# Two transformer blocks with 160 experts: gate products of the expert loop in scaled fp16 parts

**Profiler page.** How to read it: one execution, slowest core, us unless ns; L and a number is a source line. 1 busy time by engine, 2 the same in 40 slices (tenths; PEclk the granted TensorE clock), 3 DMA queues, 4 the chain that set the end, 5 groups by cost and what they waited for, 6 DMA issues and landing times.

```text
span 844.3 us, 15948 instructions
## 1 busy us (share of the span) xinstructions
PE 797.9 (94%) x4516; PEld 517.6 (61%) x4516; DVE 704.0 (83%) x1533; ACT 698.1 (83%) x1173; POOL 22.6 (3%) x39
## 2 busy tenths in 40 slices
PE   6688999999999799989999999999999999999997
PEld 3422222222222198858888888888888888888885
DVE  7879675366668848759999999999999999999997
ACT  4788999999999756778888888888888888888886
POOL 1700000000000000000000000000000000000000
PEclk9889999999999989999999999999999999999999
DMA  4000000000000000069888878888878888788883
GB/s 124 1 1 1 1 2 2 1 1 1 2 1 1 1 1 14 32 160 215 207 202 203 209 200 204 207 202 200 208 203 199 205 205 205 203 203 207 201 205 90
DMA packets 66777, 99.82 MB, mean 118 GB/s; under 512 B 29398, under 2 KB 45942, under 8 KB 66742
## 3 DMA queue, kind: packets, MB, share of 16 engines
q1 hardware_dynamic: 66742, 99.37, 48.2%
HBM read 96.98 MB, written 2.36 MB: 118 GB/s over the span
## 4 chain that ended last, share of the span: by engine, by line
PE 73%; DVE 12%; ACT 8%; issue 4%; DVEq 1%; DMA 0%; ACTq 0%
PE PS L1528 9%; PE PS L1530 9%; PE PS L1521 9%; PE PS L1522 9%; PE PS L1523 9%; PE PS L1529 9%; ACT E L446 6%; PE PS L1200 6%; PE PS L1186 2%; PE PS L1249 2%; PE PS L1152 2%; PE PS L1337 1%; PE PS L1500 1%; PE PS L1503 1%; PE PS L1327 1%
## 5 line engine op out<-in xcount | busy, mean ns | idle before, releaser
L598 ACT ACTIVATE SI<-PS 128x512 f32<-128x512 f32 x320 | 191.7, 599 | 78.2 <-PE PS L1523 66.8
L446 ACT ACTIVATE E<-PS 128x1536 f32<-128x1536 f32 x171 | 233.8, 1517 | 12.5 <-PE PS L1186 12.0
L1088 DVE TENSOR_TENSOR HM<-SI,CWB 128x512 f32<-128x512 f32 x320 | 221.4, 692 | 18.6 <-ACT SI L598 0.7
L1093 DVE TENSOR_TENSOR HLo<-HM,HH 128x512 fp32r<-128x512 f32 x320 | 219.0, 684 | 0.1
L393 ACT ACTIVATE HH<-HM 128x512 fp32r<-128x512 f32 x320 | 199.6, 624 | 0.6 <-DVE HM L1088 0.6
L1200 PE MATMUL PS<-E,VS 128*32 128x512 f32 x1024 | 135.7, 610 | 2.5 <-ACT E L446 1.3
L1521 PE MATMUL PS<-XH,wgH 128*128 128x512 f32 x320 | 133.2, 416 | 0.0
L1528 PE MATMUL PS<-HH,wdH 128*128 128x512 f32 x320 | 128.1, 400 | 0.9 <-DVE HLo L1093 0.9
L1530 PE MATMUL PS<-HH,wdL 128*128 128x512 f32 x320 | 126.4, 395 | 0.0
L1523 PE MATMUL PS<-XH,wgL 128*128 128x512 f32 x320 | 126.3, 395 | 0.0
L1522 PE MATMUL PS<-XL,wgH 128*128 128x512 f32 x320 | 126.2, 394 | 0.0
(11 more groups left out here) (232 smaller groups left out, 837.8 us busy)
## 6 DMA issues: line engine op xcount, KB each, us to landing
CWB<-combine_weights SPq DMA_DIRECT2D x320, 256.0 KB, 4.0
wg_raw<-in_L_ffn_w_gate_dram SPq DMA_DIRECT2D x80, 64.0 KB, 4.0
wd_raw<-in_L_ffn_w_down_dram SPq DMA_DIRECT2D x80, 64.0 KB, 3.6
X<-in_L_attn_x_dram SPq DMA_DIRECT2D x4, 256.0 KB, 4.0
combine_weights<-CWT SPq DMA_DIRECT2D x2, 512.0 KB, 2.9
out_dram<-X SPq DMA_DIRECT2D x4, 256.0 KB, 2.8
combine_weights<-CWT SPq DMA_DIRECT2D x2, 128.0 KB, 3.7
qkvw_raw<-in_L_attn_qkv_w_dram SPq DMA_DIRECT2D x1, 192.0 KB, 3.3
```

Source lines behind the costliest of these rows:

```text
L446: nc.scalar.activation(E[:, g % RING, 0:w, :], PS[:, 3 * (g % 2):3 * (g % 2) + w, :], ACT.Exp, scale=SCALE0).then_inc(S["exp_act"], 1)
L598: nc.scalar.activation(SI[:, slot % 2, :], bank(4 + slot % 2), ACT.Silu).then_inc(S["s_act"], 1)
L1088: TT(HM[:, slot % 4, :], SI[:, slot % 2, :], CWB[:, q, half, CH * c:CH * c + CH], ALU.mult)\
L1093: TT(HLo[:, slot % 4, :], HM[:, slot % 4, :], HH[:, slot % 4, :].bitcast(F32), ALU.subtract)\
```

**Old kernel.**

| what | value |
|---|---|
| time, median of 3 | 845.63 us |
| the profiled execution: time, span | 846.12 us, 844.3 us |
| busy in the span: PE, PEld, DVE, ACT | 797.9, 517.6, 704.0, 698.1 us |
| 100 to 200 us (first attention): PE, DVE, ACT | 94.70, 59.16, 96.10 us of 100 |
| 600 to 700 us (expert loop): PE, DVE, ACT | 100.00, 96.10, 83.00 us of 100, 450 matmuls, granted clock 1.00 |
| 500 to 700 us: weight parts on DVE (wgL, wdL) | 283 and 279 ns each, once per pair |
| idle of ACT ahead of the exponentials (L446) | 12.5 us over 171 |

**Reference program.**

```python
probs = sigmoid(x @ router_w.T + expert_bias)
top_w, top_idx = top_k(probs, 8)
combine = zeros((T, 160)).at[arange(T)[:, None], top_idx].set(2.5 * top_w / (sum(top_w) + 1e-9))
h1 = silu(einsum('th,eih->eti', x, w_gate))        # 160 experts, 64 x 128 each
h1w = h1 * combine.T[:, :, None]
routed = einsum('eti,ehi->th', h1w, w_down)
```

**Change tried.** Only the gate products change their form. The input is kept in a second pair of parts, fp16 of the input times 2^12 and its remainder; the gate weights' rows are multiplied by a power of two, split into fp16 parts, and Silu multiplies by the inverse factor. The factors come from the rows' maxima: the gate weights are loaded once more, ten blocks of 8 pairs, during the first attention, where VectorE reduces each block. The router and the shared expert keep the fp32r parts. In the loop ScalarE scales the raw weights before the transposes, which, with the making of the parts, stand one step later in the pair.

```diff
+        gsc = sb("gsc", [P, NP + 1, 2], F32)
+        now = sb("now", [P, 2, 2], F32)
+        gmax = sb("gmax", [P, NP], F32)
...
-        wgH = sb("wgH", [P, 2, P], F32R, ph1)
-        wgL = sb("wgL", [P, 2, P], F32R, ph1)
+        wgH = sb("wgH", [P, 2, P], F16, ph1)
+        wgL = sb("wgL", [P, 2, P], F16, ph1)
...
+            sp.wait_ge(S["k4_dve"], NB)
+            for k in range(NSCAN):
+                if k >= 2:
+                    sp.wait_ge(S["scan_dve"], k - 1)
+                sp.dma_start(SC[k % 2], eg_v[SCAN * k:SCAN * k + SCAN].rearrange("j p h -> p j h"))\
+                  .then_inc(S[f"scan{k % 2}"], 16)
...
-                copy(XH[:, CH * g:CH * g + CH], bank(2)).then_inc(S["xH_act"], 1)
+                copy(XH[:, CH * g:CH * g + CH], bank(2))
+                nc.scalar.activation(XH16[:, CH * g:CH * g + CH], bank(2), ACT.Copy, scale=X_SCALE).then_inc(S["x16_act"], 1)
...
+            def gate_scale(up, q, loaded):
+
+                act.wait_ge(S[f"wgl{q}"], loaded)
+                nc.scalar.activation(wg_raw[:, q, :], wg_raw[:, q, :], ACT.Copy, scale=up).then_inc(S["gs_act"], 1)
+
...
-                nc.scalar.activation(SI[:, slot % 2, :], bank(4 + slot % 2), ACT.Silu).then_inc(S["s_act"], 1)
+                nc.scalar.activation(SI[:, slot % 2, :], bank(4 + slot % 2), ACT.Silu,
+                                     scale=now[:, (slot // NC + 1) % 2, 1:2]).then_inc(S["s_act"], 1)
...
-                    if s % NC == 0 and not (last and q == 1):
+                    if s % NC == 0 and not last:
+                        gate_scale(now[:, q, 0:1], q, i * 16 + 32)
+                    if s % NC == 1 and not (last and q == 1):
...
+            def scan_gate(k):
+                dve.wait_ge(S[f"scan{k % 2}"], 16 * (k // 2 + 1))
+                nc.vector.tensor_reduce(gmax[:, SCAN * k:SCAN * k + SCAN], SC[k % 2], AX.X, ALU.max,
+                                        apply_absolute_value=True).then_inc(S["scan_dve"], 1)
...
+                STT(XL16[:, c], bank(2), X_SCALE, XH16[:, c], ALU.mult, ALU.subtract).then_inc(S["x16_dve"], 1)
...
+            def next_scale(row, q):
+
+                nc.vector.tensor_copy(now[:, q, :], gsc[:, bass.ds(row, 1), :].rearrange("p o c -> p (o c)"))
...
+                        if s % NC == NC - 1 and not last:
+                            next_scale(i * 2 + (s // NC + 3), (s // NC + 1) % 2)
...
-                MM(o, wgH[:, q, :], XH[:, c], start=True, stop=False)
-                MM(o, wgH[:, q, :], XL[:, c], start=False, stop=False)
-                MM(o, wgL[:, q, :], XH[:, c], start=False, stop=True).then_inc(S["g_pe"], 1)
+                MM(o, wgH[:, q, :], XH16[:, c], start=True, stop=False)
+                MM(o, wgH[:, q, :], XL16[:, c], start=False, stop=False)
+                MM(o, wgL[:, q, :], XH16[:, c], start=False, stop=True).then_inc(S["g_pe"], 1)
...
-                    if c == 0 and not (last and q == 1):
-                        weights_T(None if last else q, 1 - q, (i * 16 + 32, i * 16 + 16 * (1 + q)), q)
+                    if c == 1 and not (last and q == 1):
+                        weights_T(None if last else q, 1 - q, (i * 2 + (3 + q), i * 16 + 16 * (1 + q)), q)
```

More of the change, by code:

```diff
@@ L54, in two_block_layer_kernel @@
     EPS = 1e-5
+    X_SCALE = 2.0 ** 12
+    TOP_EXP, MIN_EXP = 14, 27
+    SCAN = 8
+    NSCAN = NP // SCAN
     assert D == P and T % CH == 0 and P < NE <= 2 * P and 2 * INTER == P and HD1 * H1 == P
@@ L144, in two_block_layer_kernel @@
         aoT = sb("aoT", [P, 2, P], F32, ph0)
+        scan = sb("scan", [P, SCAN, D], F32, ph0)
         QKb = sb("QKb", [P, GT * 32, HD0], F32, ph0)
@@ L147, in two_block_layer_kernel @@
         QK = [QK0[:, :, :], QKb[:, :, :], QK1[:, 0], QK1[:, 1]]
+        SC = [QKb[:, :, :].rearrange("p h d -> p (h d)").rearrange("p (j h) -> p j h", h=D), scan[:, :, :]]
         XQ, XQT = Hn, HT
@@ L154, in two_block_layer_kernel @@
         XL = sb("XL", [P, T], F32R, ph1)
+        XH16 = sb("XH16", [P, T], F16, ph1)
+        XL16 = sb("XL16", [P, T], F16, ph1)
         EK = sb("EK", [P, B, N], F32, ph1)
@@ L191, in two_block_layer_kernel @@
             "ffT_pe ffT_act ff_pe x1_dve "
-            "w2T_pe w2T_act xT_pe xH_act xL_dve h1_pe h1_act rt_pe pr_act cp_dve ct_pe ct_act "
+            "w2T_pe w2T_act xT_pe xL_dve x16_act x16_dve scan0 scan1 scan_dve gsc_dve gs_act h1_pe h1_act rt_pe pr_act cp_dve ct_pe ct_act "
             "k_pe km_dve ek_act q_pe q_act v_pe v_act ekT_pe ekT_act cx_pe cx_dve mix_pe mix_dve "
@@ L602, in high @@
                 copy(HH[:, slot % 4, :], HM[:, slot % 4, :]).then_inc(S["hi_act"], 1)
+            act.wait_ge(S["gsc_dve"], 1)
+            gate_scale(gsc[:, 0, 0:1], 0, 16)
+            gate_scale(gsc[:, 1, 0:1], 1, 16)
             w_high(1, ((wgH, 0), (wdH, 1)), (0, 0), 0)
@@ L827, in quantise_hidden, with gate_scales @@
                 dve.drain()
+            def scan_gate(k):
+                dve.wait_ge(S[f"scan{k % 2}"], 16 * (k // 2 + 1))
+                nc.vector.tensor_reduce(gmax[:, SCAN * k:SCAN * k + SCAN], SC[k % 2], AX.X, ALU.max,
+                                        apply_absolute_value=True).then_inc(S["scan_dve"], 1)
+            def gate_scales():
+                e = gmax[:, :].bitcast(I32)
+                up, back = gsc[:, 0:NP, 0].bitcast(I32), gsc[:, 1:NP + 1, 1].bitcast(I32)
+                dve.drain()
+                TS(e, e, 23, None, ALU.logical_shift_right)
+                dve.drain()
+                TS(e, e, MIN_EXP, None, ALU.max)
+                dve.drain()
+                nc.vector.memset(gsc[:, :, :], 0.0)
+                dve.drain()
+                TS(up, e, -1, 254 + TOP_EXP, ALU.mult, ALU.add)
+                TS(back, e, -(TOP_EXP + 12), None, ALU.add)
+                dve.drain()
+                TS(up, up, 23, None, ALU.logical_shift_left)
+                TS(back, back, 23, None, ALU.logical_shift_left).then_inc(S["gsc_dve"], 1)
             def residual():
@@ L912, in _ @@
             inputs_T(2)
+            scan_gate(0)
             gate_out(6)
@@ L915, in _ @@
             gate_out(7)
+            scan_gate(1)
             output(7)
             hidden(6)
+            scan_gate(2)
             quantise_hidden(2, 1)
@@ L920, in _ @@
             quantise_hidden(3, 1)
+            scan_gate(3)
             second_queries(2)
@@ L924, in _ @@
             quantise_hidden(4, 1)
+            scan_gate(4)
             gate_out(8)
             hidden(7)
+            scan_gate(5)
             quantise_hidden(5, 1)
@@ L929, in _ @@
             output(9)
+            scan_gate(6)
             inputs_T(3)
@@ L933, in _ @@
             hidden(9)
+            scan_gate(7)
             divide(8)
             gate_out(10)
+            scan_gate(8)
             gate_out(11)
@@ L938, in _ @@
             hidden(10)
+            scan_gate(9)
             quantise_hidden(6, 1)
             gate_out(12)
+            gate_scales()
             divide(9)
@@ L990, in x_low @@
             def x_low(g):
-                dve.wait_ge(S["xH_act"], g + 1)
+                dve.wait_ge(S["x16_act"], g + 1)
                 c = slice(CH * g, CH * g + CH)
                 TT(XL[:, c], bank(2), XH[:, c].bitcast(F32), ALU.subtract).then_inc(S["xL_dve"], 1)
+                STT(XL16[:, c], bank(2), X_SCALE, XH16[:, c], ALU.mult, ALU.subtract).then_inc(S["x16_dve"], 1)
             def choose(r):
@@ L1077, in w_low @@
                 for dst, hi, at in what:
-                    last = TT(dst[:, q[at], :], bank(6 + at_bank)[:, P * at:P * at + P], hi[:, q[at], :].bitcast(F32),
-                              ALU.subtract)
+                    last = TT(dst[:, q[at], :], bank(6 + at_bank)[:, P * at:P * at + P], hi, ALU.subtract)
                 last.then_inc(S["wgl_dve"], 1)
@@ L1094, in low, with gate_hi, down_hi @@
                     .then_inc(S["lo_dve"], 1)
-            w_low(1, ((wgL, wgH, 0), (wdL, wdH, 1)), (0, 0), 0)
-            w_low(2, ((wgL, wgH, 0),), (1, 1), 1)
+            def gate_hi(q):
+                return wgH[:, q, :]
+            def down_hi(q):
+                return wdH[:, q, :].bitcast(F32)
+            def next_scale(row, q):
+                nc.vector.tensor_copy(now[:, q, :], gsc[:, bass.ds(row, 1), :].rearrange("p o c -> p (o c)"))
+            next_scale(1, 1)
+            next_scale(2, 0)
+            w_low(1, ((wgL, gate_hi(0), 0), (wdL, down_hi(0), 1)), (0, 0), 0)
+            w_low(2, ((wgL, gate_hi(1), 0),), (1, 1), 1)
             weigh(0, 0, 32)
@@ L1110, in expert_steps @@
                     q = s // NC
-                    if s % NC == 0 and not (last and q == 1):
-                        what = ((wdL, wdH, 1),) if last else ((wgL, wgH, 0), (wdL, wdH, 1))
+                    if s % NC == 1 and not (last and q == 1):
+                        down_part = (wdL, down_hi(1 - q), 1)
+                        what = (down_part,) if last else ((wgL, gate_hi(q), 0), down_part)
```

(12 more changed lines are left out.)

**Outcome.** Change in run time: -0.34%.

The kernel after took 843.87 us (median) beside 847.18 us for the kernel before: ratio 0.9966, 95% interval 0.9958 to 0.9974, so 2 to 4 us faster. The prediction had been 836 us against 845.63 us, or 9.6 us faster.

A forecast was written before the change was run, and what follows sets the result against it. TensorE was taken to set the expert loop's pace. From 845.6 us, 14.5 came off for the loop and 5 were added (3 for input groups and first weights, 2 for scans): 836 us, 8 in 10 between 825 and 850.

The forecast's parts named there:

- The loop is bound by TensorE, and fp16 matmuls start closer together: Expert loop: TensorE sets the pace; matmuls of 512 fp16 columns start 0.217 us apart, fp32r ones 0.232 us.
- 14.5 us off the loop: Expert loop: 0.015 us less on each of 960 matmuls, 14 to 15 us in all, entered as 14.5.
- ScalarE's and VectorE's new work in the loop fits under TensorE: Expert loop: per pair a 128x128 scaling on ScalarE, a tiny VectorE copy and perhaps longer Silu fit under TensorE's time.
- Ten scans cost 2 us, since VectorE is 59% busy there: First attention: ten row-maximum scans of about 1.2 us on VectorE cost 2 us, as TensorE's side work waits in order.
- The slower way that the prediction named: Loop gains nothing, fp16 matmuls also 0.232 us apart; scans stall exponentials about 1 us each, plus 3 us: about 858 us.
- 3 us for input groups and entry: Before the loop: a ScalarE pass of about 0.5 us ahead of HT per input group, and first weights' scaling: 3 us.

**Why the prediction was wrong.**

It forecast 9.6 us less, and about 3 us less came (ratio 0.9966, 0.9958 to 0.9974); the 843.87 us lie in the range of 825 to 850 that it gave. The mechanism was right; the sum failed on the size of two terms, the scans above all and the loop's gain next. The loop gave 12.1 us, and some 8 us of it were lost ahead of the loop. Main cause of that loss: the scans of the weight maxima, put into the fixed order of the first attention, made TensorE's side work and with it the exponentials wait. With the same scans at places where VectorE had been idle the ratio is 0.9891, 6.3 us less than the change as made. With a constant factor in the loop, the ratio is 0.9943 with the scans at their places in the change and 0.9877 without them, 5.6 us less.

- **The loop is bound by TensorE, and fp16 matmuls start closer together: right.** The interval was estimated at 0.217 us for 512 columns and measured at 0.216; fp32r has 0.232. With the gate products alone put back to fp32r and all else kept, the loop takes 460.8 us, as before the change (460.7), and the kernel 856.04 us. The Trainium skill, in "TensorE: Matmul & The Clock Gate", under "Wait — 56ns, not 53.3ns?", gives 215.7 ns between matmuls of 512 columns at the higher clock; the trace agrees for fp16 and not for fp32r.
- **14.5 us off the loop: somewhat too much.** 12.1 us came off (448.6 us), 2.4 us short. Twice 12.1 is 24.2, and with all six products in fp16 27.1 us come off, so the mix of types loses part. In the trace of the change, from the last fp32r matmul of a step to the first fp16 one of the next it is 0.24 us, and that one's weight load starts only with its matmul; that this makes up the missing 2.4 us is not shown.
- **ScalarE's and VectorE's new work in the loop fits under TensorE: right.** Without the scaling of raw weights, the copies of factors and the scale column the loop takes 449.1 us, no less. Silu did become longer, 690 ns in place of 599, as guessed.
- **Ten scans cost 2 us, since VectorE is 59% busy there: wrong, the step that failed.** From the first exponential to the last it is 256.1 us in place of 250.6, 5.5 more, and to the first copy of the next stage 4.6 more. A busy share says nothing of the place. Two scans stood in a stretch in which VectorE had no pause, ahead of a copy that frees TensorE's side bank; TensorE waited 3.35 us there and the exponentials 2.50 us in place of 0.43. After that TensorE's granted clock was 0.50, the 1.2 GHz level, for 2.7 us, so that the delay outlasted the scans: at 172 us the exponentials were 0.05 us later than in the kernel before, at 221 us 4.6 us. The slower way that the prediction named held such stalls of 1 us for each scan, but with no gain in the loop.
- **3 us for input groups and entry: right in size, half of it by another mechanism.** The wait for the first scaled weights, which the prediction named, cost 1.9 us (the shared expert's four Silu calls span 9.9 us, 8.0 before and 8.0 without that wait). The four input groups cost 1.5 us (their normalised copies, HT, start over 25.6 us, 24.1 before), but not by the extra ScalarE pass ahead of HT: with that pass put behind HT it is 25.6 us again. With the fp16 parts made by GpSimd instead, the first three groups start over 15.0 us, as before the change, and 16.5 in the change as made, so the extra passes over the groups' PSUM bank and TensorE's wait for the last of them cost it; which of the two passes counts for how much is not shown. Together it is 3.0 us, since 0.4 us came back between the last group and the Silu calls.

Without the scans and with a constant factor the kernel takes 0.9877 of the time before (0.9860 to 0.9894), some 10 us less. That this is near the forecast's 9.6 us is chance: the loop gives less than the forecast had, 11.4 us, and what the forecast took off for the scans and for the first weights' wait is not in that kernel.

**What to carry to other kernels.**

Work added to an engine with free time is priced by the row that it stands ahead of: look for the idle time right before that row, and put the work where there is some. With the scans in such places and the first weights scaled earlier, the change gives 0.9870 in place of 0.9966. Where matmuls of 512 columns set the pace, fp16 parts start 0.216 us apart and fp32r parts 0.232 us, and it pays to change all of them: six of six gave 27.1 us, three of six 12.1.

**What the runs showed that was not expected.**

- A stall of TensorE can cost twice. After 3.3 us with almost no matmuls the granted clock was 0.50 for 2.7 us, and eight weight loads with their transposes took 0.77 us in place of 0.45. With the scans moved, a wait of 1.9 us ahead of the loop was followed by 2 us at 0.50; in the change as made the same wait was not.
- GpSimd beside VectorE isn't free. With GpSimd adding and scaling fp32 tiles in SBUF, four of VectorE's normalisations of a 128x128 tile took 0.63 to 1.28 us in place of 0.34, and the kernel as a whole lost what it had gained elsewhere: ratio 1.0004 (0.9989 to 1.0020). The Trainium skill, in "SBUF — State Buffer", under "Who interferes with whom", says that GpSimd's ports are a pair that VectorE's two-port operations use too, and that the second to come is blocked for a whole instruction. The trace agrees in that the two longest ended just after a GpSimd instruction did (at 341.76 us beside 341.68, and at 340.29 beside 340.22), while others kept their 0.34 us; in which mode VectorE worked is not shown.
- In the changed loop fp16 weight loads of 128x128 take 96 to 100 ns, fp32r ones 188 to 190. Both are hidden behind the matmul ahead, all but the first fp16 one after an fp32r matmul.
